# Row maxima in two bf16 parts, fewer fillers, and a later subtraction on GpSimd

### What does this kernel compute?

```python
h = relu(layernorm(x)); x = x + gru_graph(h, adj)          # 3 rounds of aggregate and GRU
h = relu(layernorm(x))                                      # attention, 8 heads of 16
s = where(adj > 0, q @ k.T / 4, -1e9)                       # per head, 1024 x 1024
x = x + (softmax(s) @ v) @ Wo + bo
for act, mask in ((elu, nodemask), (relu, 1)):              # two graph attention layers
    h = relu(layernorm(x)); Wh = h @ W
    e = leaky_relu((Wh @ a1)[:, None] + (Wh @ a2)[None, :], 0.2)
    x = x + act(softmax(where(adj > 0, e, -9e15)) @ Wh * mask)
```

### What does the change do?

The row maxima and the tops of the graph layers are cut into two bf16 parts (`MAX_PARTS`) in place of three, so `cut_maxima` and `maxima` have two VectorE operations fewer, and each pair one DMA fewer. The second part is the rest rounded to bf16. The keys keep three parts. `WARM_MAXIMA` goes from 9 to 3. GpSimd cuts the keys of the first graph layer before it subtracts 1 from `xs`, and the subtraction now waits for all tiles to be normalised.

```diff
+MAX_PARTS = 2
-WARM_START, WARM_QKV, WARM_SCORES, WARM_NORM, WARM_HALF, WARM_MAXIMA = 21, 14, 8, 20, 10, 9
+WARM_START, WARM_QKV, WARM_SCORES, WARM_NORM, WARM_HALF, WARM_MAXIMA = 21, 14, 8, 20, 10, 3
...
-                for p in range(PARTS):
+                for p in range(MAX_PARTS):
                     sp.dma_start(q_rows[ROWS + p:ROWS + p + 1, 2 * hp:2 * hp + 2, :],
                                  maxrow[p * 2 * T:(p + 1) * 2 * T, hp % 2, :]).then_inc(max_in[hp], 16)
...
-            for h in range(2):
-                pool.wait_ge(S["norm_ready"], 2 * T + (h + 1) * TH)
-                x_h = xs[:, h * TH:(h + 1) * TH, :]
-                pool.tensor_scalar(x_h, x_h, 1.0, None, ALU.subtract).then_inc(S["less_one"], 1)
...
+            cut_keys(0)
+            pool.wait_ge(S["norm_ready"], 3 * T)
+            for h in range(2):
+                x_h = xs[:, h * TH:(h + 1) * TH, :]
+                pool.tensor_scalar(x_h, x_h, 1.0, None, ALU.subtract).then_inc(S["less_one"], 1)
             pool.wait_ge(S["less_one"], 2)
-            cut_keys(0)
             deviations(0, 1)
...
-                c = [maxpart[:, hp % 2, p * 2 * T:(p + 1) * 2 * T] for p in range(PARTS)]
-                rest = maxrest[:, hp % 2, :]
+                c = [maxpart[:, hp % 2, p * 2 * T:(p + 1) * 2 * T] for p in range(MAX_PARTS)]
                 dve.wait_ge(S["slot_free"], slot_at[("row", hp, T - 1, 1)] + 1)
                 link(v.tensor_copy(c[0], rowmax[:, hp, :]))
-                link(v.tensor_tensor(rest, rowmax[:, hp, :], c[0], ALU.subtract))
-                link(v.tensor_copy(c[1], rest))
-                v.tensor_tensor(c[2], rest, c[1], ALU.subtract).then_inc(S["maxpart_ready"], 1)
+                v.tensor_tensor(c[1], rowmax[:, hp, :], c[0], ALU.subtract).then_inc(S["maxpart_ready"], 1)
...
                     link(v.tensor_copy(part[0], gx[:, c]))
-                    link(v.tensor_tensor(gx[:, c], gx[:, c], part[0], ALU.subtract))
-                    link(v.tensor_copy(part[1], gx[:, c]))
-                    v.tensor_tensor(part[2], gx[:, c], part[1], ALU.subtract).then_inc(S["top_ready"], 1)
+                    v.tensor_tensor(part[1], gx[:, c], part[0], ALU.subtract).then_inc(S["top_ready"], 1)
```

More of the change, by code:

```diff
@@ L84, in build @@
         alone_row = sb("alone_row", [TH, 2, P], BF16)
-        top_parts = sb("top_parts", [P, 2, TH, PARTS], BF16)
+        top_parts = sb("top_parts", [P, 2, TH, MAX_PARTS], BF16)
         key_parts = sb("key_parts", [P, T, PARTS], BF16)
@@ L116, in build @@
         rowmax = sb("rowmax", [P, PAIRS, 2 * T])
-        maxrest = sb("maxrest", [P, 2, 2 * T])
-        maxpart = sb("maxpart", [P, 2, PARTS * 2 * T], BF16)
-        maxrow = sb("maxrow", [PARTS * 2 * T, 2, P], BF16)
+        maxpart = sb("maxpart", [P, 2, MAX_PARTS * 2 * T], BF16)
+        maxrow = sb("maxrow", [MAX_PARTS * 2 * T, 2, P], BF16)
         pvs = sb("pvs", [P, 2, HALF])
@@ L309, in _ @@
                 filled += 1
-            for dst, value in ((left_rows[:], 0.0), (right_rows[:], 0.0), (left_rows[0:PARTS, :], -1.0),
+            for dst, value in ((left_rows[:], 0.0), (right_rows[:], 0.0), (left_rows[0:MAX_PARTS, :], -1.0),
                                *((right_rows[at:at + PARTS, :, :], 1.0) for at in KEY_AT)):
@@ L508, in empty @@
                     if hp >= 2:
-                        dve.wait_ge(max_in[hp - 2], 16 * PARTS)
-                    v.tensor_copy(maxrow[:, hp % 2, :], psum[0:PARTS * 2 * T, bank, :].bitcast(BF16)[:, 0:P]
+                        dve.wait_ge(max_in[hp - 2], 16 * MAX_PARTS)
+                    v.tensor_copy(maxrow[:, hp % 2, :], psum[0:MAX_PARTS * 2 * T, bank, :].bitcast(BF16)[:, 0:P]
                                   ).then_inc(S["slot_free"], 1)
@@ L585, in maxima @@
                     c = slice(half * TH, (half + 1) * TH)
-                    part = [top_parts[:, half, :, p] for p in range(PARTS)]
+                    part = [top_parts[:, half, :, p] for p in range(MAX_PARTS)]
                     dve.wait_ge(S["rowmax_done"], k * T + (half + 1) * TH)
@@ L797, in top_rows @@
                     act.wait_ge(S["top_psum"], 2 * k + half + 1)
-                    a.copy(right_rows[0:PARTS, half, :], psum[0:PARTS, bank_a[k][1], :]).then_inc(S["toprow_ready"], 1)
+                    a.copy(right_rows[0:MAX_PARTS, half, :], psum[0:MAX_PARTS, bank_a[k][1], :]).then_inc(S["toprow_ready"], 1)
                 if k == 0:
@@ L946, in fill @@
                     pe.wait_ge(S["maxpart_ready"], use[1] + 1)
-                    last = nc.tensor.transpose(psum[0:PARTS * 2 * T, bank, :].bitcast(BF16)[:, 0:P],
+                    last = nc.tensor.transpose(psum[0:MAX_PARTS * 2 * T, bank, :].bitcast(BF16)[:, 0:P],
                                                maxpart[:, use[1] % 2, :], identb_s[:])
@@ L1000, in scores @@
                        start=True, stop=False)
-                    mm(psum[:, 4 + n % 3, :], k_rows[0:ROWS + PARTS, 2 * hp + j // 2, kt * P:(kt + 1) * P],
-                       q_rows[0:ROWS + PARTS, 2 * hp + j // 2, (j % 2) * HALF:(j % 2 + 1) * HALF],
+                    mm(psum[:, 4 + n % 3, :], k_rows[0:ROWS + MAX_PARTS, 2 * hp + j // 2, kt * P:(kt + 1) * P],
+                       q_rows[0:ROWS + MAX_PARTS, 2 * hp + j // 2, (j % 2) * HALF:(j % 2 + 1) * HALF],
                        start=False, stop=True).then_inc(S["score_ready"], 1)
@@ L1045, in _ @@
                     keep_warm(WARM_SCORES, 4)
-                pe.wait_ge(max_in[hp], 16 * PARTS)
+                pe.wait_ge(max_in[hp], 16 * MAX_PARTS)
                 for kt in range(T):
@@ L1129, in columns_to_rows @@
                     for i in range(TH):
-                        last = mm(psum[at:at + PARTS, a_banks[1], i * P:(i + 1) * P], parts[:, i, :], identb_s[:], start=True, stop=True)
+                        last = mm(psum[at:at + parts.shape[2], a_banks[1], i * P:(i + 1) * P], parts[:, i, :], identb_s[:], start=True, stop=True)
                     return last
```

### What did one profiled run look like?

One profiled execution on the slowest core, in us unless ns is written; L12 is line 12 of the kernel. 1 busy time (PEld: TensorE's weight loads), 2 busy tenths in 40 slices (PEclk: granted clock), 3 DMA queues, 4 the chain that ended last, 5 costly groups with the idle time before them and its releaser, 6 DMA issues.

```text
span 332.9 us, 4098 instructions; the slowest of 8 cores (326.3 to 332.9 us)
## 1 busy us (share of the span) xinstructions
PE 296.5 (89%) x1451; PEld 137.8 (41%) x1469; DVE 214.1 (64%) x450; ACT 139.3 (42%) x260; POOL 59.0 (18%) x44
## 2 busy tenths in 40 slices
PE   7897999987937589999999899999989899997994
PEld 2442344434511033323332333222464467843784
DVE  0978428167549939834883989326056797859972
ACT  1415235161530006557554555577411536414460
POOL 0205999982100000000000000000006000110000
PEclk9999899995967559999999999999979999999999
DMA  6989700000179800000000000000000000000001
GB/s 162 335 276 255 252 0 0 2 1 0 24 137 119 99 3 0 0 2 1 0 2 1 18 2 0 1 18 16 1 2 0 0 3 0 2 0 0 2 23 41
DMA packets 6115, 14.99 MB, mean 45 GB/s; under 512 B 1472, under 2 KB 1472, under 8 KB 6096
## 3 DMA queue, kind: packets, MB, share of 16 engines
q1 hardware_dynamic: 5856, 13.89, 17.2%
q10 hardware_dynamic: 144, 0.66, 0.9%
q0 software_dynamic: 96, 0.20, 0.3%
HBM read 10.63 MB, written 0.52 MB: 34 GB/s over the span
## 4 chain that ended last, share of the span: by engine, by line
PE 68%; DVE 12%; issue 6%; DMA 5%; ACT 5%; SPq 2%; POOL 0%; DVEq 0%; ACTq 0%
PE banks L1012 9%; PE banks L1180 8%; PE banks L1001 8%; PE banks L999 7%; PE banks L943 7%; DMA k_rows<-in_adj 5%; PE banks L883 4%; PE banks L838 4%; PE banks L1086 2%; PE banks L1148 2%; DVE junk L579 2%; PE banks L894 2%; PE banks L893 2%; PE banks L895 2%; SPq L249 1%
## 5 line engine op out<-in xcount | busy, mean ns | idle before, releaser
L753 ACT ACTIVATE work<-banks 128x512 f32<-128x512 f32 x128 | 68.0, 601 | 76.7 <-PE banks L1001 76.6
L503 DVE CUSTOM_DVE_ANT_0 junk<-banks,noedge 128x1024 bf16<-128x1024 f32 x64 | 76.9, 1224 | 19.8 <-PE banks L943 17.4
L943 PE MATMUL banks<-k_rows,q_rows 96*128 96x512 bf16 x128 | 43.2, 436 | 9.0 <-DMA k_rows<-kp 5.7
L1001 PE MATMUL banks<-q_rows,k_rows 99*128 99x512 bf16 x128 | 48.8, 382 | 1.3 <-issue 0.9
L291 POOL TENSOR_TENSOR rstd<-var,minus_half 128x4 f32<-128x4 f32 x8 | 8.1, 1021 | 207.2 <-DVE var L402 207.2
L999 PE MATMUL banks<-noedge_t,identb_s 128*128 128x512 bf16 x116 | 44.2, 381 | 0.4 <-ACT work L753 0.4
L1180 PEld LDWEIGHTS banks<-wh,work 128*128 128x128 f32 x256 | 31.7, 191 | 5.9 <-ACT work L819 2.1
L1012 PE MATMUL banks<-work,vp 128*32 128x512 f32 x256 | 33.8, 605 | 0.0
L1180 PE MATMUL banks<-wh,work 128*128 128x129 f32 x256 | 33.2, 278 | 0.4
L819 ACT ACTIVATE work<-work 128x512 f32<-128x512 f32 x32 | 19.9, 629 | 19.7 <-DVE work L607 16.5
L943 PEld LDWEIGHTS banks<-k_rows,q_rows 96*128 96x128 bf16 x128 | 11.4, 105 | 38.4 <-issue 19.1
(11 more groups left out here) (155 smaller groups left out, 343.3 us busy)
## 6 DMA issues: line engine op xcount, KB each, us to landing
stage<-in_adj SPq DMA_DIRECT2D x4, 512.0 KB, 10.9
k_rows<-in_adj SPq DMA_DIRECT2D x4, 512.0 KB, 13.7
stage<-in_adj_t SPq DMA_DIRECT2D x4, 512.0 KB, 7.5
k_rows<-in_adj_t SPq DMA_DIRECT2D x4, 512.0 KB, 12.0
q_rows<-qp SPq DMA_DIRECT2D x6, 192.0 KB, 6.5
k_rows<-kp SPq DMA_DIRECT2D x6, 192.0 KB, 12.5
late_s<-in_late_pack SPq DMA_DIRECT2D x1, 647.0 KB, 15.9
gru_s<-in_gru_pack ACTq DMA_DIRECT2D x1, 643.0 KB, 8.0
```

The costliest lines, as they stand in the source:

```text
L503: v.tensor_tensor_reduce(junk[:, n % 2, :], two_banks(bank), noedge[:, t, :], 1.0, LOWEST, ALU.add, ALU.max, rowmax[:, hp, a * T + t:a * T ...
L753: a.activation(work[:, n % PROBS, :], psum[:, 4 + n % 3, :], ACT.Exp).then_inc(S["prob_ready"], 1)
L943: last = mm(psum[:, bank + h, :], q_rows[0:ROWS, 2 * hp + a, t * P:(t + 1) * P], k_rows[0:ROWS, 2 * hp + a, halves[h]], start=True, stop=True)
L1001: mm(psum[:, 4 + n % 3, :], k_rows[0:ROWS + PARTS, 2 * hp + j // 2, kt * P:(kt + 1) * P], q_rows[0:ROWS + PARTS, 2 * hp + j // 2, (j % 2) ...
```

### How fast was the old version?

| | |
|---|---|
| time, median of 3 | 333.26 us (332.42 to 333.85) |
| the profiled execution | 335.18 us; spans of the cores 326.3 to 332.9 us |
| granted TensorE clock, by core | 0.937 to 0.962 |
| TensorE matmul busy | 296.5 us (89%) |
| VectorE busy | 214.1 us (64%) |
| ScalarE busy | 139.3 us (42%) |
| GpSimd busy | 59.0 us (18%) |
| TensorE's wait for VectorE in the loop of the first graph layer, at 274.87 us | 0.23 us |

### What was predicted before the run?

Short latencies chained across engines were taken to bound the leads and attention's start, TensorE the loops behind; 0.5 + 0.28 + 0.41 + 0.4 + 0.42 = 2.0 us saved gave 331.3 us, range 330.2 to 333.4.

### What happened to the run time?

About level: a run takes 0.39% less time than it did.

The changed kernel takes 332.56 us in the median of 20 runs (330.74 to 334.05), the kernel before 333.76 us beside it; the ratio is 0.9961 (0.9944 to 0.9978), 1.3 us. The profiled execution took 331.6 us.

What follows compares the result with a forecast made beforehand.

Steps and rivals of the forecast that it cites:

- GpSimd's subtraction beside VectorE's normalisation, 0.5 us: First graph layer's lead: the two engines contend; subtracting later gets back 0.45 to 0.6 us, call it 0.5.
- Three fillers in the first layer's lead, 0.28 us, with ScalarE's key copies binding next: First graph layer's lead: nine fillers hold TensorE; with three, ScalarE's key copies bind next, saving 0.28 us.
- Two small operations fewer in the second layer's lead, 0.41 us: Second graph layer's lead: TensorE waits for the maxima's last part; two VectorE operations fewer give 0.41 us.
- The same two inside each loop, 0.4 us for both: Graph layers' loops: maxima(1) sheds two VectorE operations where TensorE waits 0.23 us; 0.4 us for both layers.
- Two parts fewer before attention's first scores, 0.42 us: Attention's first pair: parts cost 0.18 us each plus a hand-over; two fewer save 0.42 us, once.
- Later pairs of attention: nothing: Attention after the first pair: maxima are cut under TensorE's loop, so no gain.
- A fall of the clock in the leads held for unlikely: Second layer's lead: idle TensorE might drop to 1.2 GHz, time near 334.5 us; held unlikely, slower overall 0.08.

### Why was the prediction right or wrong?

The forecast was 331.3 us, 2.0 us less than before, range 330.2 to 333.4. Measured were 332.56 us and a gain of 1.3 us (ratio 0.9961, 0.9944 to 0.9978; the forecast gain would be 0.9940). The direction and the range held; the gain was put too large by half, and the outcome is the one within 0.5%, which had a chance of 0.34 against 0.58 for more. Of the 1.3 us by which the time was off, 0.5 are the starting point: the kernel before took 333.26 us in the three runs at hand and 333.76 in the twenty beside the change. The sum was wrong in both directions, gains and losses left out partly cancel, and so it is partly luck that it came this close.

**Main cause.** The change makes the stages some 2.5 us shorter on a core that keeps its clock (the terms are below). TensorE's granted clock takes about half of it back. The larger part goes at the end of attention: there TensorE idles for 0.70 and 0.88 us between short tasks, and with two-part maxima the clock fell to 1.2 GHz on all 14 cores whose lead, the time from the first matmul for the row maxima to attention's first scores, was long (26.1 us), with three parts on 5 of 13 (26.5 us). A fall costs 1.3 us (128.66 against 127.35 us from the first scores to the next normalisation), and the slowest core of every profile had a long lead. With seven fillers put into those two idle spells no core fell, and the changed kernel took 0.9926 (0.9898 to 0.9954) of the time before instead of 0.9961; with nine fillers in the graph leads too, 0.9909 (0.9882 to 0.9935), where nine fillers without those seven gave 0.9972 (0.9948 to 0.9997). The kernel before with the seven fillers took 0.9977 (0.9947 to 1.0008), within noise of no change. The pair with three fillers in the leads is not clear of noise by itself, as its intervals overlap; the pair with nine is.

Step by step:

- *GpSimd's subtraction beside VectorE's normalisation, 0.5 us.* Right in kind, a little small: 0.68 us (2.82 to 2.14), and with the subtraction moved alone the ratio was 0.9974. The forecast looked at the last normalisation alone; two were stretched, to 0.63 and 0.72 us where the others took 0.34. The two small operations that the subtraction now stretches (0.17 to 0.58 us) were covered by slack, as forecast. The Trainium skill, "SBUF — State Buffer", section "Who interferes with whom", names `copy`, `cast` and `tensor_scalar` among the VectorE operations that can contend with GpSimd for a shared pair of ports. The trace agrees: of the four small operations that started beside the subtraction the `TENSOR_SCALAR` and the `CAST` took 0.58 us, and two `SCALAR_TENSOR_TENSOR` 0.15 and 0.17.
- *Three fillers in the first layer's lead, 0.28 us, with ScalarE's key copies binding next.* The lead is 0.25 us shorter. But the gain is spent again in the loops: on the kernel before, three fillers alone made the lead 0.24 us shorter and the two loops 0.63 us longer together, ratio 1.0016 (0.9984 to 1.0047).
- *Two small operations fewer in the second layer's lead, 0.41 us.* 0.42 (9.48 to 9.06).
- *The same two inside each loop, 0.4 us for both.* 0.18 each (23.49 to 23.31), 0.36.
- *Two parts fewer before attention's first scores, 0.42 us.* 0.41 to 0.44 on the long-lead cores (26.50 to 26.08).
- *Later pairs of attention: nothing.* Wrong: 0.13 us at the end of each of three pairs, 0.4 us, as the transpose of 32 columns follows the product sooner than one of 48.
- *A fall of the clock in the leads held for unlikely, because the page showed full clock through idle spells of up to 0.8 us.* This is the step that failed. In the changed kernel idle spells of 1.25 us (second lead) and two of 0.70 us close together (first lead) brought a fall in 7 of 16 places. Over the three kernels with three fillers it was 31 of 48, and over the seven profiles with nine 0 of 112. The forecast knew the place but priced it at 3 us for a rare event; it was a frequent event worth 0.4 us in the mean (0.1 to 1.2 us where it came).
- *The clock at the end of attention* was not in the forecast at all, though the change does nothing there but arrive earlier. In the profile before, 3 of 8 cores already had the fall, behind idle spells of 0.70 and 0.88 us; it is the 7 in the clock line of the page before. So the length of one idle spell was no measure of the risk.

The sum again, an estimate for an average core with a long lead: 0.44 (attention's lead) + 0.4 (pairs) + 0.68 (normalisations) + 0.36 (loops) + 0.42 (second lead) = 2.3 us. The fillers give 0.25 in the first lead, 2.5 us in all, and their falls take 0.39 (0.10 and 0.24 in the two loops, 0.05 in the second lead, mean of the changed kernel's cores). The falls at the end of attention take 1.3 us on the 8 of 13 long-lead cores that did not fall before, 0.8 us. That leaves 1.4 us; 1.3 were measured. The same sum gives 0.9920 for the changed kernel with the seven fillers, where no fall is left at the end of attention and the 0.5 us of those before the change comes back too (0.9926 measured), 0.9975 for two parts alone (0.9971), 0.9955 for nine fillers in the changed kernel (0.9972, its interval from 0.9948). It is not a sum for the slowest core itself: of the long-lead cores one with a fall is oftener the slowest (in two of the three unfilled profiles with three parts it was), so for the time of the slowest the 0.8 us is rough.

The Trainium skill, "TensorE: Matmul & The Clock Gate", section "HAM oscillation — how this bites in real kernels", shows a loop whose clock falls in its waits again and again, so that each burst of work begins slow. The trace shows single falls, not a repeated one, behind idle spells of 0.70 to 1.67 us: 1.3 us for one at the end of attention (0.2 for the two that came late), 0.1 to 1.2 us for one in the graph leads and loops.

Open stays what the clock looks at when it decides. The runs show which cores fall, by how their scores start against the return of the clock (an edge between 0.40 and 0.45 us with three parts), and not why the edge lies there; no run shifted that start and nothing else. The mean span of all cores supports the account less sharply than the time of the slowest: with three fillers in the leads it was 327.12 us without the seven fillers and 327.16 with them, in another set of runs.

### What carries over to other kernels?

A filler count is part of a balance: before it is cut, ask for the granted clock of the stretch behind it on every core, as the price falls in the loop that follows and only on some cores. Here some 0.4 us saved early went with falls 120 us later on cores that had kept their clock; look in all cores' records at every place where short tasks of TensorE alternate with waits, and fill those first. On a kernel whose time is that of the slowest of eight cores, price an event by how often it hits the late cores.

### What did the runs show of the hardware?

- Fillers were free where TensorE waits: with seven of them in 0.70 and 0.88 us of idle time the stretch from attention's first scores to the next normalisation stayed at 127.3 us on cores of the kernel before that had no fall either way.
- In the same kernel the clock fell on some cores and not on others, and which it was went by how attention's first scores, 120 us earlier, stood to the return of the clock (0.43 us or more ahead: 19 of 19 such cores fell unfilled; closer or behind: 2 of 37). The same idle time, 0.88 of 4 us, stood beside a granted clock of 0.62 on one core and of 1.00 on another.
- A VectorE operation on 128x4 elements, 0.17 us alone, can take 0.58 us beside GpSimd's subtraction of 128x512; of four such operations that started beside it two were stretched, the `TENSOR_SCALAR` and the `CAST`, and two `SCALAR_TENSOR_TENSOR` were not.
- A transpose of 32 columns starts 0.89 us after the product ahead of it began, one of 48 columns 1.00 us.
